# Earlier release of raw weight chunks, and a new order at the stage ends, in a gated feed-forward kernel

### What is the reference?

```python
xn = layernorm(x)
s = silu(xn @ w_gate.T)                     # 8192 x 11008
s[rows, idx of the 5504 smallest |s|] = 0   # per token
a = (s * (xn @ w_up.T)) @ w_down.T
base = xn @ W_base.T + b_base
gate = softmax(xn @ W_gate.T); thr = sigmoid(xn @ W_thr + b_thr) * 0.125
w = relu(gate - thr); w /= sum(w)           # 8 experts of rank 16
moe = einsum(xn @ A_w, w, B_w) * 2
y = x + a + base + moe
```

### Which lines change?

A raw chunk is given back (`pRW`) when TensorE begins the third product of the chunk, and no longer when it begins the next chunk; `pCH` stays for the sums' buffers. The four x sums of product 6 are made between the first and the second chunk's weight sums, and TensorE waits for them only ahead of that product. The four loads of the first two selection tiles are issued at chunk counts 0, 3, 5 and 7, and the counting steps begin one group later. The thresholds are worked out one group earlier; they are turned on VectorE and stored as four transfers whose rows are 32 contiguous values, instead of one transfer of single values. Eleven pairs in place of nine are masked back in the up stage, in its last eleven groups; the down stage masks 23 pairs in place of 25.

```diff
--- before.py
+++ after.py
...
@@ -120,15 +120,15 @@
 
 NRES = 9
 P_OWN = NP - NRES
-NRM = 9
+NRM = 11
 LATEP = 6
 DPAIRS = (list(range(P_OWN, NP)) + list(range(NRM - LATEP)) + list(range(NRM, P_OWN))
           + list(range(NRM - LATEP, NRM)))
 DTILES = [pr + NP * r for pr in DPAIRS for r in range(2)]
 
 JOBS = []
-for _u in range(P_OWN, NP):
-    JOBS += [("r", _u - P_OWN), ("o", _u)]
+for _u in range(P_OWN - 2, NP):
+    JOBS += [("r", _u - P_OWN + 2)] + ([("o", _u)] if _u >= P_OWN else [])
 JOBS += [("d", _p) for _p in range(NRM, P_OWN)]
 JIDX = {p: n for n, (_, p) in enumerate(JOBS)}
 NJU = NRM + NRES
...
@@ -155,8 +155,8 @@
 TA = (0, 1, 2, 3, 4, 5)
 TD = (6, 7)
 
-CNT_AT = list(range(1, 17)) + list(range(19, 35))
-TH_G = NQ + 32
+CNT_AT = list(range(2, 18)) + list(range(20, 36))
+TH_G = NQ + 31
 
 
 def build_program():
...
@@ -447,11 +451,13 @@
             sync.wait_ge(pHD, NM)
             sync.wait_ge(pG, NEV)
             sync.wait_ge(pMT, 1)
-            sync.wait_ge(vXS, 1)
+            sync.wait_ge(vX6, 1)
             for p in range(2):
                 ld_sel(selA, TA[0], p).then_inc(dSLA[p], 16)
+                sync.wait_ge(pCH, 3 + 2 * p)
             for p in range(2):
                 ld_sel(selD, TD[0], p).then_inc(dSLD, 16)
+                sync.wait_ge(pCH, 7)
 
             for n in range(1, len(TA)):
                 for q in range(2):
...
@@ -462,11 +468,11 @@
                     for q in range(2):
                         ld_sel(selD, TD[1], q).then_inc(dSLD, 16)
 
-            sync.wait_ge(vTH, 1)
-            with nc.allow_non_contiguous_dma(reason="thresholds"):
-                sync.dma_start(out=th_h.rearrange("m p -> p m"), in_=th16[:, :]
+            sync.wait_ge(vTT, 1)
+            for q in range(4):
+                sync.dma_start(out=th_h[:, 32 * q:32 * q + 32], in_=thT[32 * q:32 * q + NM, :]
                                ).then_inc(dTH, 16)
-            sync.wait_ge(dTH, 16)
+            sync.wait_ge(dTH, 64)
             sync.dma_start(out=thb[:, :],
                            in_=th_h.rearrange("m p -> (m p)").unsqueeze(0).to_broadcast(
                                [128, TOK])).then_inc(dTB, 16)
...
@@ -483,10 +489,11 @@
                     sync.wait_ge(vPR, JIDX[j - 1] + 1)
                 sync.dma_start(out=sb[0][:, :], in_=s_h[j, :, :]).then_inc(dSB[0], 16)
                 sync.dma_start(out=ub[j % 2][:, :], in_=u_h[j, :, :]).then_inc(dUB[j % 2], 16)
-                if j >= 1:
-                    sync.wait_ge(vPR, JIDX[P_OWN + j - 1] + 1)
-                sync.dma_start(out=sb[1][:, :], in_=s_h[P_OWN + j, :, :]
-                               ).then_inc(dSB[1], 16)
+                if j >= 3:
+                    sync.wait_ge(vPR, JIDX[P_OWN + j - 3] + 1)
+                if j >= 2:
+                    sync.dma_start(out=sb[1][:, :], in_=s_h[P_OWN + j - 2, :, :]
+                                   ).then_inc(dSB[1], 16)
                 sync.wait_ge(vPR, JIDX[j] + 1)
                 sync.dma_start(out=p_h[j, :, :], in_=ub[j % 2][:, :]).then_inc(dPS[j % 2], 16)
 
...
@@ -568,7 +575,8 @@
             def ld(n):
                 g, k, nk = CHUNKS[n]
                 if n >= NRAWS:
-                    gpsimd.wait_ge(pCH, n - NRAWS + 1)
+
+                    gpsimd.wait_ge(pRW, n - NRAWS + 1)
                 s = n % NRAWS
                 c = 4 * nk * 128
                 gpsimd.dma_start(
...
@@ -704,6 +712,10 @@
                     for j, p in enumerate(PRODS):
                         q = 7 * g + j
                         bank = ps[q % 8]
+                        if j == 2:
+                            release(pRW)
+                        if n == 0 and p == 6:
+                            tensor.wait_ge(vX6, 1)
                         if k0 == 0:
                             if q < 8:
                                 tensor.wait_ge(aEV, NEV - 8 + 1 + [
...
@@ -1176,13 +1188,17 @@
                         scalar=stp[t][:, ITERS - 2:ITERS - 1], in1=mid[:, t:t + 1],
                         op0=OP.mult, op1=OP.add))
                 dw()
-                di(vector.tensor_copy(out=th16[:, :], in_=mid[:, :]))
-                dw()
-                di(vector.tensor_tensor(out=tf8[:, :], in0=th16[:, :], in1=mid[:, :],
+                di(vector.tensor_copy(out=th16[:, 0:NM], in_=mid[:, :]))
+                dw()
+                di(vector.tensor_tensor(out=tf8[:, :], in0=th16[:, 0:NM], in1=mid[:, :],
                                         op=OP.is_gt))
                 dw()
-                vector.tensor_tensor(out=th16.bitcast(U16)[:, :], in0=th16.bitcast(U16)[:, :],
+                vector.tensor_tensor(out=th16.bitcast(U16)[:, 0:NM],
+                                     in0=th16.bitcast(U16)[:, 0:NM],
                                      in1=tf8[:, :], op=OP.subtract).then_inc(vTH, 1)
+
+                vector.wait_ge(vTH, 1)
+                vector.transpose(thT[:, :], th16[:, :]).then_inc(vTT, 1)
 
             def mask(S, U, T, P, n):
 
...
@@ -1245,10 +1262,6 @@
                     di(xsum(p, n))
                     dw()
             vector.engine_nop().then_inc(vMX, 1)
-            vector.wait_ge(dTS[0], 64 * len([t for t in TURNS if t[0] == 0]))
-            for n in range(4):
-                di(xsum(6, n))
-            dw()
             vector.engine_nop().then_inc(vXS, 1)
 
             def start_steps():
...
@@ -1270,6 +1283,11 @@
             steps = 0
             vector.wait_ge(dTS[2], 64)
             sums(0)
+            vector.wait_ge(dTS[0], 64 * len([t for t in TURNS if t[0] == 0]))
+            for n in range(4):
+                di(xsum(6, n))
+            dw()
+            vector.engine_nop().then_inc(vX6, 1)
             sums(1)
             for g in range(NG):
                 n0, n1 = CHUNK0[g], CHUNK0[g + 1]
...
@@ -1285,8 +1303,8 @@
                 if step:
                     count(steps, 1)
                     steps += 1
-                if u >= P_OWN:
-                    mask_back(u - P_OWN)
+                if u >= P_OWN - 2:
+                    mask_back(u - P_OWN + 2)
                 sums(n0 + 3)
                 if n1 < NCH:
                     sums(n1)
```

More of the change, by code:

```diff
@@ L219, in build_program @@
     mid = small("mid", NM)
-    th16 = small("th16", NM, F16, 2)
+    th16 = small("th16", 32, F16, 2)
+    thT = small("thT", 32, F16, 2)
     tf8 = small("tf8", NM)
@@ L350, in build_program @@
         pCH = sem("pCH")
+        pRW = sem("pRW")
         pMT = sem("pMT")
@@ L370, in build_program @@
         vXS = sem("vXS")
+        vX6 = sem("vX6")
         vMX = sem("vMX")
@@ L380, in build_program @@
         vTH = sem("vTH")
+        vTT = sem("vTT")
         vPR = sem("vPR")
@@ L1217, in _ @@
             di(vector.memset(rmx[:, :], 0.28))
+            di(vector.memset(th16[:, :], 0.0))
             vector.wait_ge(dCON, 32)
```

### Where does the old version spend its time?

The page is one execution under the profiler, slowest core; times in us unless marked ns, Lnnn a source line. Parts: engine busy times, 40 slices in busy tenths (PEclk is TensorE's granted clock), DMA queues, the critical chain, the costliest instruction groups (busy, mean ns, idle before and its releaser), DMA issues.

```text
span 4080.3 us, 47936 instructions; the slowest of 8 cores (4052.2 to 4080.3 us)
## 1 busy us (share of the span) xinstructions
PE 3922.6 (96%) x18328; PEld 1775.4 (44%) x18328; DVE 1609.2 (39%) x2426; ACT 1171.0 (29%) x812; POOL 365.7 (9%) x694
## 2 busy tenths in 40 slices
PE   6999999999998999999999999799889999999999
PEld 3444444445443344444444444344334444444444
DVE  5111221111322778868887555488641000000000
ACT  3100000000101989898989960000000000000000
POOL 1000000000000111111101111000000000000000
PEclk8899999999999999999999999899999999999999
DMA  9357776666566676766666665877986566556654
GB/s 229 77 98 129 124 133 113 121 113 110 89 124 125 135 151 122 145 134 129 112 125 126 110 115 107 109 168 167 261 216 150 108 124 124 121 107 124 123 120 89
DMA packets 215217, 531.22 MB, mean 130 GB/s; under 512 B 44112, under 2 KB 100944, under 8 KB 211792
## 3 DMA queue, kind: packets, MB, share of 16 engines
q0 software_dynamic: 99360, 357.72, 52.6%
q1 hardware_dynamic: 115632, 170.44, 13.1%
HBM read 733.18 MB, written 101.19 MB: 204 GB/s over the span
## 4 chain that ended last, share of the span: by engine, by line
PE 74%; DVE 12%; DMA 9%; issue 4%; DVEq 0%; ACT 0%; SPq 0%; POOLq 0%; ACTq 0%
PE q L629 74%; DMA raw<-wuF 5%; DVE junkD L1145 2%; DMA raw<-wbF 2%; DMA xb<-x 2%; DVE tsm L1065 1%; DVE tsm L1063 1%; DMA ph<-u_scr 1%; DVE tsm L1061 1%; DVE tmp L1193 1%; DVE tmp L1198 1%; DVE ph L1200 1%; DVE junkD L1142 1%; DVE uo L1101 1%; DVE tmp L1190 1%
## 5 line engine op out<-in xcount | busy, mean ns | idle before, releaser
L629 PE MATMUL q<-ph,raw 128*128 128x512 f16 x5504 | 1196.2, 381 | 27.6 <-DVE ph L1200 24.3
L629 PE MATMUL q<-xv,tsm 128*128 128x512 f16 x4720 | 1070.1, 380 | 2.5 <-DVEq L1133 1.3
L877 ACT ACTIVATE junkA<-selA,mid 128x5504 int8<-128x5504 f16 x192 | 937.4, 4882 | 90.2 <-DMA selA<-a_scr 73.0
L629 PEld LDWEIGHTS q<-ph,raw 128*128 128x128 f16 x5504 | 538.6, 98 | 685.0 <-issue 41.4
L629 PEld LDWEIGHTS q<-xv,tsm 128*128 128x128 f16 x4720 | 461.9, 98 | 566.7 <-issue 16.8
L629 PE MATMUL q<-xv,gw 128*128 128x512 f16 (+2 forms) x2800 | 625.2, 382 | 7.1 <-ACT b L805 7.1
L629 PE MATMUL q<-b,gw 128*128 128x512 f16 (+2 forms) x2800 | 624.0, 382 | 0.0
L629 PE MATMUL q<-xv,raw 128*128 128x512 f16 x1888 | 456.0, 385 | 84.0 <-DVEq L1068 83.1
L960 DVE TENSOR_TENSOR rmx<-rmx,ss 128x512 f16<-128x512 f16 x172 | 73.1, 425 | 933.8 <-ACT ss L816 933.0
L629 PEld LDWEIGHTS q<-xv,gw 128*128 128x128 f16 x2800 | 275.1, 99 | 339.2 <-issue 51.8
L629 PEld LDWEIGHTS q<-b,gw 128*128 128x128 f16 x2800 | 275.4, 99 | 332.6 <-issue 44.2
(11 more groups left out here) (97 smaller groups left out, 1200.6 us busy)
## 6 DMA issues: line engine op xcount, KB each, us to landing
gw<-wgF POOLq DMA_DIRECT2D x172, 512.0 KB, 9.9
raw<-wuF POOLq DMA_DIRECT2D x172, 512.0 KB, 6.4
raw<-wdF POOLq DMA_DIRECT2D x112, 448.0 KB, 5.3
raw<-wbF POOLq DMA_DIRECT2D x64, 512.0 KB, 6.7
raw<-wdF POOLq DMA_DIRECT2D x56, 480.0 KB, 5.0
s_scr<-ss SPq DMA_DIRECT2D x172, 128.0 KB, 3.9
u_scr<-uo POOLq DMA_DIRECT2D x34, 512.0 KB, 7.6
selA<-a_scr SPq DMA_DIRECT2D x12, 1376.0 KB, 12.8
```

Of the source, the lines that this page charges most:

```text
L629: ins = tensor.matmul(out, lhsT, rhs, start=start, stop=stop)
L877: ins = scalar.activation(out=junkA[:, :], in_=selA[:, p * HALF:(p + 1) * HALF], func=AT.Sign, bias=mid[:, t:t + 1], scale=-1.0, accum_out ...
```

### How long did it take before?

| | |
|---|---|
| time, median of 3 | 4064.36 us (4059.66 to 4070.02) |
| profiled execution, its time and its span (slowest core) | 4081.81 us, 4080.3 us |
| spans of the 8 cores in it | 4052.2 to 4080.3 us |
| granted clock of the cores | 0.983 to 0.990 |
| TensorE busy | 3922.6 us (96%), 18328 matmuls recorded |
| VectorE busy | 1609.2 us (39%) |
| ScalarE busy | 1171.0 us (29%) |
| moved by the core's transfers | 531.22 MB |

### What was expected?

TensorE was taken to bound the span, so only its idle time could go. Terms of -38, -19, -4 and -8 summed to -69 us, counted as -58, giving 4006 us, range 3978 to 4035.

### What happened to the run time?

The kernel now needs 2.5% less time.

| | before | after |
|---|---|---|
| median | 4064.28 us (4059.66 to 4070.02) | 3966.07 us (3966.01 to 3966.59) |
| ratio | | 0.9751, 95% interval 0.9735 to 0.9767 |
| spans of the 8 cores, profiled execution | 4052.2 to 4080.3 us | 3950.7 to 3964.5 us |
| first product of the base stage, median of the cores | 1281.6 us | 1277.6 us |
| base and up stages, first to last product, median | 1552.3 us | 1458.0 us |

A forecast was written before the change was run, and what follows sets the result against it.

The forecast's parts named there:

- raw chunks given back 4.3 us earlier: Product stages: the earlier release leaves 12 of 49.9 us of TensorE's waits for weight-block sums, -38 us.
- The store of the thresholds: Product stages, 2560 to 2700 us: four contiguous stores leave 5 of 23.6 us of waits, -19 us.
- The x sums: First product, waiting 9.61 us: x sums, 4.63 us of it, move behind the first chunk's other products, -4 us.
- Two fewer masks in the down stage: Down stage: two fewer of 25 masked pairs, 6 us each, end it 12 us earlier; counted as -8 us.
- The discount: Whole kernel: -69 us counted as -58, the profiled core being slowest, 16 us over the median, with the longest waits.

### Why was the prediction right in direction and too small in size?

The prediction was 4006 us with a range down to 3978; the kernel took 3966.07. The direction was right, and all four steps gave time. The sizes were not: two terms were too small, one was twice too large because its mechanism was priced wrongly, and a discount had no ground.

**The main cause: raw chunks given back 4.3 us earlier.** The change frees a raw buffer after two of a chunk's seven products instead of at the chunk's end. Put alone into the kernel before, it shortens the base and up stages by 57 us (1552.3 to 1495.1, ratio of the whole 0.984); taken alone out of the changed kernel, it lengthens them by 55. It works by hiding and not by speeding up: on core 2 a raw load lands in 6.8 us at the median (6.2 before), but VectorE waits 32.0 us for raw loads where it waited 314.7. With the release after five products, 1.7 us early, about half of the gain in the stages was there. The prediction priced this at 38 us. The failed step is that it took the recorded waits (49.9 us, less 12 that should stay) for their cost. First, on the slowest core only 6.7 us of waits stayed beside the first product's, and the release also took some 5 us of the waits around the threshold store, which this term had left out. Second, a late chunk costs more than its recorded wait: with the release put back, 135 chunks of one core held 23.8 us of recorded waits and were 35.5 us over the undisturbed 6.04 us a chunk, and on the other cores the excess was 1.3 to 1.4 times the waits. Two things are seen to add to it. A recorded matmul lasts 0.38 us while its successor starts 0.216 us after it (28 in 6.04 us), so a gap is recorded only from the modelled end on, and a gap below 0.16 us not at all. And TensorE starts slowly after a longer wait: behind waits of 3.04 and 3.45 us the next eight matmuls took 3.54 and 3.57 us instead of 1.89, with a granted clock of 0.57 from 1776 to 1780 us, behind the first of them. The Trainium skill, page "Perfetto Trace Analysis", section "Identifying the Most-Contended Engine", says that matmul busy share is a poor measure of nearness to the peak, because matmuls are pipelined. The trace agrees: for the same 18328 recorded matmuls TensorE of core 2 counts as busy for 3896.2 us before and 3876.7 us after, so a part of the lost time stood in the busy time. (The slowest core before shows 3922.6 us, but it also had a lower clock in the gate stage.)

**The store of the thresholds.** It was priced at 19 us and is worth 29: put alone into the kernel before, the contiguous store shortened the stages by 28.6 us, and the waits between 2500 and 2640 us of the span, where the store stands, fell from 25.3 to 3.2 us (medians of the cores). The prediction took 23.6 us of waits from one core and left 5 of them. The failed step is again that recorded waits were taken for the cost: it left out that the restart after a gap is slow. In the kernel before, on core 2, the eight matmuls after a wait of 26.84 us took 3.17 us instead of 1.89, and the granted clock of the stretch from 2581 to 2591 us was 0.75. The transfer of 1024 single values took 23.6 to 40.2 us to land over the cores. On core 2 a raw load on another queue, issued 4.9 us behind it, reached VectorE 36.2 us after its issue, and from 2555 to 2568 us the transfer engines moved 26 GB/s while their packets took up all their time. The four contiguous stores, of 32 rows of 64 bytes in all, let the load that waits for them go 3.0 to 5.1 us after the first was issued in the changed kernel, and 5.9 to 8.1 us after it when put alone into the kernel before. The Trainium skill, page "DMA: Bandwidth & Descriptors", section "Why small descriptors are slow (HBM only)", gives the reason as a fixed overhead for each packet and fixed metadata for each operation. The trace agrees in direction: the same 2 KB in 32 pieces instead of 1024 took 3.0 to 8.1 us instead of 23.6 to 40.2.

**The x sums.** Moving them behind the first weight sums was priced at 4 us. The first product's wait fell from 9.61 to 4.73 us, and the stage begins 4 us earlier. This step was right.

**Two fewer masks in the down stage.** They were priced at 8 us and are worth about 4: the stage fell from 1219.8 to 1216.4 us, and rose to 1220.6 with nine pairs masked back in the changed kernel. Over all eight kernels measured, the stage takes 1215.0 to 1216.4 us with 23 masks and 1219.2 to 1220.6 us with 25. The failed step is "two fewer masks end it 12 us earlier", at 6 us a mask: by the cores' medians the last mask starts 144.6 us into the stage instead of 148.6, 4 us earlier, and the stage is shorter by as much. The pace is then not that of the masks' own work, of which VectorE does 107 of the first 150 us on core 2. The transfer engines are fully taken in the first 90 us of the stage, and the two pairs have to be loaded all the same, as finished products, so that only two loads of 512 KB fall away. As an estimate from the trace, 1.05 MB at the 252 GB/s moved there take 4.2 us. That fits the 4 us, but no run isolated it.

**The discount.** The terms summed to 69 us, and 11 were taken off because the profiled core was the slowest and so, it was said, had the longest waits. It had not: its 83.1 us stand among 81.4 to 92.7 us on the eight cores. It was behind because its first product in the base stage came at 1301 us where six of the cores began at 1279 to 1283; its granted clock over the first 400 us was 0.91, and 0.99 on core 2. Without the discount the forecast would have been 3995 us, still 29 us too slow.

Release and store, each alone, give 57.2 + 28.6 = 85.8 of the 94.3 us of the stages. By the ratios of the whole time they give 1.6 and 0.8% of the 2.5%. The other 8.5 us have no run of their own, but the traces show where most of them lie. Between 1270 and 1330 us of the span the cores wait for the sums 19.4 us at the median before, 14.5 with the release alone, 7.4 with everything but the release, and 4.7 with the whole change. Of these, 9.6 are the first product's wait in the first two and 4.7 in the last two, and that wait lies ahead of the stages. Inside them 9.8, 4.9, 2.7 and 0 us are left, so the new order at the start of the base stage takes some 5 us of waits that the release leaves. Which part of that order does it, the spread selection loads, the x sums or the counting steps, was not separated.

### What carries over to other kernels?

Where a producer waits for a load in many places and the compute engine waits a little in each, look at when the buffer is given back. Its last reader may be done long before the stage that holds it; here a release moved by 4.3 us of a 6 us step was worth 1.4 to 1.6% of the time. Price such small waits from the starts of equal pieces of work, and not from the recorded idle time, which here held some 70% of the cost. Before counting the work that is moved out of a stage, ask what paces that stage: two masks of 6 us each were worth 4 us together. Before a slow core is used to scale a gain, compare the waits of all cores and look where that core fell behind.

### What was not expected of the hardware?

A store of 2 KB in single 2-byte values held back 512 KB loads on another queue, though its own bytes are few: on core 2 VectorE idled 33.92 us for a load that takes 6.2 us at the median there, and the transfer engines were taken up at 26 GB/s. An earlier release is no sure cover for it. With the release alone the longest wait of TensorE around the store was 4.9 to 13.2 us, where it was 10.6 to 26.8 before, and the waits together fell from 25.3 to 19.8 us at the median. With the store of single values in the changed kernel they came to 24.2 us: several raw loads were late, and on core 7 the first mask's loads, issued only once the store had landed, held VectorE for another 12.13 us.
